# Graph attention, linear attention and a mixture of experts in one kernel: edge tables prepared during the load of x, a shorter node pass, and the linear attention spread over the edge loop

## The diff under test

- Edge tables: destinations, sources and edge features are loaded first, the weights go to ACT's queue, and x follows. The arithmetic of the tables stands on DVE, PE and ACT beside the load of x and its statistics.
- Node pass: written out for 50 tiles. Keys are computed transposed, two tiles at a time, and only their maximum is kept; the values are left out, and no keys or values are kept on the chip. The transposed rows go to a table in device memory (xnT_table) instead of to xnT. The buffers for xnTs, hrow and wrow hold two tiles each and there are four of a kind; one of the two casts of the three-part split goes to ACT. The initial state is stored in pieces during the pass.
- Linear attention: each step of the edge loop takes one "slot". In 50 steps this is one tile of keys and values (with the exponentials and one product for the context, summed on DVE), then 5 steps fold, and in 50 steps one tile of xn times Wmix is added to X. The products stand where 7 of the 15 keep_busy products stood, in the bank of the sums; the four before the messages now wait until DVE has read it. The rows come back from xnT_table, a pair of tiles a load. The bias goes in with a product of one row instead of an addition to all of X.

The diff, cut to its core (the table arithmetic on DVE is moved as it was):

```diff
+PT = 2 * T
+PB = 4
+PAIR_DMAS = 5
+OWN = 3
+INIT_TILES = 4
...
+        xnTs = [xs, lent[:, rows_at:rows_at + KC * PT].rearrange("p (k e) -> p k e", k=KC),
+                more_xs[:, 0, :, :], more_xs[:, 1, :, :]]
+        hrows = [hrow[:, 0, :, :], hrow[:, 1, :, :], more_hrow[:, 0, :, :], more_hrow[:, 1, :, :]]
+        wrows = [wrow[:, 0, :, :], wrow[:, 1, :, :]]
+        wrows += [more_wrow[:, n, :].bitcast(BF16).rearrange("p (b f) -> p b f", b=2) for n in range(2)]
+        taken = 0
+        xn4 = lent[0:T, win_at:win_at + 4 * D].rearrange("p (b f) -> p b f", b=4)
...
+        FIRST_USE = {"kv": 0, "last": NT, "fold": NT + 1, "mix": NT + 5}
+        FOLDS = 4
+        sbank = bank[6]
+
+        def use_of(slot):
+
+            return FIRST_USE[slot[0]] + slot[1]
+
+        def steps_of(eng, pair):
+
+            pair(0, ("kv", 0), ("kv", 1))
+            with eng.Fori(1, SL - 1) as i:
+                pair(i, ("kv", 2 * i), ("kv", 2 * i + 1))
+            pair(SL - 1, ("kv", NT - 2), ("kv", NT - 1))
+            pair(SL, ("last", 0), ("fold", 0))
+            pair(SL + 1, ("fold", 1), ("fold", 2))
+            pair(SL + 2, ("fold", 3), None)
+            with eng.Fori(SL + 3, 2 * SL + 2) as i:
+                pair(i, ("mix", 2 * i - 2 * SL - 6), ("mix", 2 * i - 2 * SL - 5))
+            pair(2 * SL + 2, ("mix", NT - 2), ("mix", NT - 1))
+            pair(2 * SL + 3, None, None)
...
+            sp.dma_start(nat_dst[:, :].bitcast(I32), dst.rearrange("(g e) -> g e", e=GE)).then_inc(f_nat[0], 16)
+            sp.dma_start(nat_src[:, :].bitcast(I32), src.rearrange("(g e) -> g e", e=GE)).then_inc(f_nat[2], 16)
+            sp.wait_ge(s_const, FIRST)
+            sp.dma_start(nat_next[0:G - 1, :], dst.rearrange("(g e) -> g e", e=GE)[1:G, 0:1]).then_inc(f_nat[1], 16)
+            sp.dma_start(nat_ea[:, :], edge_attr_3.rearrange("(g e) c -> g (e c)", e=GE)).then_inc(f_nat[3], 16)
+            sp.wait_ge(s_wload, WEIGHT_LOADS * 16)
...
-            with sp.Fori(0, NT // 2) as i:
-                for par in range(2):
-                    t = 2 * i + par
-                    node_rows = node_table[bass.ds(t * T, T), :]
-                    window_rows = window_table[bass.ds(t * T, T), :]
-                    sp.wait_ge(s_hrow, t + 3)
+            sp.wait_ge(s_init, 2)
+            for half in range(2):
+                sp.dma_start(window_table[N:N + 2 * T, half * NP * HD // 2:(half + 1) * NP * HD // 2]
+                             .rearrange("(t p) c -> p t c", p=T),
+                             zhalf[:, :].unsqueeze(1).broadcast_to([T, 2, NP * HD // 2])).then_inc(f_pad, 16)
+            sp.wait_ge(f_natd, NAT_STEPS)
+            sp.dma_start(loc_table, nat_loc16[:, 0:GE]).then_inc(f_tab, 16)
+            sp.dma_start(break_table, nat_new[:, :]).then_inc(f_tab, 16)
+
+            state_tiles = state_table.rearrange("(t p) c -> p t c", p=T)
+            for q in range(SL):
+                node_rows = node_table[q * PT:(q + 1) * PT, :].rearrange("(b p) c -> p b c", p=T)
+                window_rows = window_table[q * PT:(q + 1) * PT, :].rearrange("(b p) c -> p b c", p=T)
+                sp.wait_ge(s_hrow, 2 * q + 2)
+                for rows in SPLIT:
+                    sp.dma_start(node_rows[rows, :, :], hrows[q % PB][rows, :, :]).then_inc(s_pair[q % PB], 16)
+                sp.wait_ge(s_xnTs, 2 * q + 2)
+                sp.dma_start(xnT_table[:, :, q * PT:(q + 1) * PT], xnTs[q % PB]).then_inc(s_pair[q % PB], 16)
+                sp.wait_ge(s_wp, 2 * q + 2)
+                sp.wait_ge(s_wb, 2 * q + 2)
+                sp.wait_ge(s_wd, 2 * q + 2)
+                for rows in SPLIT:
+                    sp.dma_start(window_rows[rows, :, :], wrows[q % PB][rows, :, :]).then_inc(s_pair[q % PB], 16)
+                if q % 2 == 0:
+                    part = slice(q // 2 * INIT_TILES, (q // 2 + 1) * INIT_TILES)
                     for rows in SPLIT:
-                        sp.dma_start(node_rows[rows, :], hrow[rows, par, :]).then_inc(s_hst[par], 16)
-                    sp.wait_ge(s_wv, 4 * t + 12)
-                    for rows in SPLIT:
-                        sp.dma_start(window_rows[rows, :],
-                                     wrow[rows, par, :, :].rearrange("p n f -> p (n f)")).then_inc(f_wst[par], 16)
-
-            sp.wait_ge(s_init, 2)
-            for rows in SPLIT:
-                sp.dma_start(state_table.rearrange("(t p) c -> p t c", p=T)[rows, :, :],
-                             init_row[rows, :].unsqueeze(1).broadcast_to([rows.stop - rows.start, NT + 2, SR])
-                             ).then_inc(s_initst, 16)
+                        sp.dma_start(state_tiles[rows, part, :],
+                                     init_row[rows, :].unsqueeze(1).broadcast_to([rows.stop - rows.start, INIT_TILES, SR])
+                                     ).then_inc(s_initst, 16)
...
+                sp.wait_ge(m_sw, FIRST_USE[kind] + 2 * s)
+                sp.dma_start(xs, xnT_table[:, :, bass.ds(s * PT, PT)]).then_inc(m_xl, 16)
...
-                    po.wait_ge(s_xnTs, t + 3)
-                    po.tensor_copy(xnT[:, :, bass.ds(t * T, T)], xnTs[:, par, :, :]).then_inc(s_xnTr, 1)
-
-            po.wait_ge(s_xnTr, NT + 2)
-            po.wait_ge(s_rows, NT + 2)
-            with po.Fori(0, NT // 2) as i:
-                po.wait_ge(s_mix, 2 * i + 1)
-                po.tensor_copy(xnTs[:, 0, :, :], xnT[:, :, bass.ds(2 * T * i, T)]).then_inc(s_stage[0], 1)
-
-            for par in range(2):
-                po.wait_ge(s_hst[par], NT // 2 * 16 * SPLITS)
-            po.wait_ge(s_initst, 16 * SPLITS)
+            for n in range(PB):
+                po.wait_ge(s_pair[n], pairs_out(n))
...
-            with pe.Fori(0, NT // 10) as i:
-                for j in range(10):
-                    if j % 5 == 0:
-                        pe.wait_ge(s_kexp, 2 * i + j // 5 + 1)
-                    k_exp = kexp[:, j // 5, j % 5, :]
-                    v_rows = KV[:, bass.ds(10 * i + j, 1), QK:2 * QK].rearrange("p a f -> p (a f)")
-                    pe.matmul(bank[6][:, 0:QK], k_exp, v_rows, start=False, stop=False)
-                    pe.matmul(bank[7][:, 0:1], k_exp, onescol[:, :], start=False, stop=False).then_inc(s_ctx, 1)
-            pe.matmul(bank[6][:, 0:QK], zrow[:, :], zrow[:, :], start=False, stop=True)
...
-                    pe.wait_ge(s_stage[par], i + 1)
-                    pe.wait_ge(s_mixed, t + 1)
-                    for k in range(KC):
-                        mm = pe.matmul(bank[par][0:T, 0:D], xnTs[:, par, k, :], Wmix[:, k, :],
-                                       start=(k == 0), stop=(k == KC - 1))
-                    mm.then_inc(s_mix, 1)
...
+            def turn(t):
+                pe.wait_ge(s_xn, t + 1)
+                if t >= 2:
+                    pe.wait_ge(s_xnTs, t - 1)
+                for k in range(KC):
+                    mm = pe.transpose(bank[t % 2][:, k * T:(k + 1) * T], xn4[:, t % 4, k * K:(k + 1) * K], ident[0:T, 0:T])
+                mm.then_inc(s_xnT, 1)
+
+            def node_rows(t):
+                pe.wait_ge(s_xnTs, t + 1)
+                if t >= 4:
+                    pe.wait_ge(s_hrow, t - 3)
+                for k in range(KC):
+                    mm = pe.matmul(bank[2 + t % 4][0:T, 0:HR], xnTs[t // 2 % PB][:, k, t % 2 * T:(t % 2 + 1) * T],
+                                   Wnode[:, k, :], start=(k == 0), stop=(k == KC - 1))
+                mm.then_inc(s_rows, 1)
+
+            def keys(q):
+                if q >= 2:
+                    pe.wait_ge(s_kr, q - 1)
+                for k in range(KC):
+                    mm = pe.matmul(bank[6 + q % 2][:, 0:PT], Wqkv[:, k, QK:2 * QK], xnTs[q % PB][:, k, :],
+                                   start=(k == 0), stop=(k == KC - 1))
+                mm.then_inc(s_kt, 1)
+
+            turn(0)
+            for t in range(NT):
+                if t + 1 < NT:
+                    turn(t + 1)
+                node_rows(t)
+                if t % 2:
+                    keys(t // 2)
...
+            def context():
+                return pe.matmul(sbank[:, 0:QK + 1], kx, vx, start=True, stop=True)
+
+            def keys_values(b, k):
+                mm = pe.matmul(sbank[0:T, 2 * QK:4 * QK], xs[:, k, b * T:(b + 1) * T], Wqkv[:, k, QK:3 * QK],
+                               start=(k == 0), stop=False)
+                if k == KC - 1:
+                    mm = pe.matmul(sbank[0:T, 2 * QK:3 * QK], ones[0:1, 0:T], nkmax[:, :], start=False, stop=True)
+                return mm
+
+            def mix_rows(b, k):
...
+            def attend(slot, b, chunk):
+
+                kind, n = slot
+                if chunk == 1:
+                    pe.wait_ge(m_sr, use_of(slot) + 1)
+                    if kind == "kv" and not (isinstance(n, int) and n == 0):
+                        pe.wait_ge(m_ke, n)
+                        pe.wait_ge(m_kv, n)
+                        context()
+                    if kind == "last":
```

(253 more changed lines are left out.)

536 lines of the change are left out of this document (243 added, 293 removed).

## The program it belongs to

```python
xn = _layernorm(x, axis=-1)
x = x + gnn(xn, ...) + mix(xn[None], W_qkv, W_out, b_out)[0]
x = x + ffn(_layernorm(x)[None], ...)[0]

# gnn
h = (x @ W.T).reshape(n, H, D)
alpha = einsum(h[src], a_src) + einsum(h[dst], a_dst) + sum(relu(edge_attr @ edge_W.T + edge_b) * h[dst])
alpha = where(alpha >= 0, alpha, 0.2 * alpha)
ex = exp(alpha - segment_max(alpha, dst)[dst])
attn = ex / max(segment_sum(ex, dst)[dst], 1e-10)
out = segment_sum(h[src] * attn, dst) + bias

# mix (4 heads of 32)
q, k, v = split(xn @ W_qkv)
k = softmax(k, over all nodes);  context = k^T v;  out = (context applied to q * 32**-0.5) @ W_out + b_out
```

## The kernel as it stood

| | |
|---|---|
| time, median of 3 | 3453.57 us (3450.79 to 3460.13) |
| the profiled execution's own time, and its span | 3449.88 us, 3448.1 us |
| busy PE / DVE / ACT / POOL | 2808.5 (81%) / 2659.3 (77%) / 1743.9 (51%) / 2102.9 (61%) us |
| chain that ended last, by engine | PE 34%, DVE 22%, issue 17%, POOL 11%, DMA 7%, ACT 5% |
| DMA | 400.76 MB moved, mean 116 GB/s |

### Profiler output for the unedited kernel

How to read it: one execution, slowest core, us unless ns; L and a number is a source line. 1 busy time by engine, 2 the same in 40 slices (tenths; PEclk the granted TensorE clock), 3 DMA queues, 4 the chain that set the end, 5 groups by cost and what they waited for, 6 DMA issues and landing times.

```text
span 3448.1 us, 64307 instructions
## 1 busy us (share of the span) xinstructions
PE 2808.5 (81%) x12128; PEld 1772.2 (51%) x12128; DVE 2659.3 (77%) x5850; ACT 1743.9 (51%) x4487; POOL 2102.9 (61%) x1786
## 2 busy tenths in 40 slices
PE   3786388888888888888888888888888888279998
PEld 2574144544444444444444454444444445278887
DVE  6846588888889888888888888888888888634445
ACT  1322465555556555555556555555655555034443
POOL 1101578887888787888887888888888886300000
PEclk9968599999999999999999899999999989569999
DMA  5351455555555555555555555555555553300000
GB/s 128 117 146 48 123 140 135 136 137 136 133 137 139 136 137 135 137 137 135 136 136 138 131 139 135 138 132 138 137 137 132 137 136 96 81 25 18 18 18 21
DMA packets 388395, 400.76 MB, mean 116 GB/s; under 512 B 189978, under 2 KB 321637, under 8 KB 387929
## 3 DMA queue, kind: packets, MB, share of 16 engines
q0 software_dynamic: 211200, 226.32, 27.2%
q1 hardware_dynamic: 177169, 174.16, 18.9%
HBM read 348.04 MB, written 50.44 MB: 116 GB/s over the span
## 4 chain that ended last, share of the span: by engine, by line
PE 34%; DVE 22%; issue 17%; POOL 11%; DMA 7%; ACT 5%; DVEq 1%; SPq 1%; ACTq 0%; POOLq 0%
POOL shared L777 11%; PE bank L1028 9%; DMA shared<-node_table,src_g 5%; DVE early L1569 4%; DVE shared L1643 3%; PE encP L978 3%; PE bank L988 3%; DVE early L1563 3%; ACT early L1205 3%; PE hdP L1117 2%; PE bank L1117 2%; PE encP L1106 2%; PE hdP L1106 2%; PE bank L1031 2%; PE encP L920 1%
## 5 line engine op out<-in xcount | busy, mean ns | idle before, releaser
L777 POOL DMA_INDIRECT shared<-node_table,src_g x1650 | 2029.0, 1230 | 533.4 <-issue 474.5
L1028 PE MATMUL bank<-shared 125*128 125x264 f32 x3300 | 912.4, 417 | 92.9 <-DVE shared L1643 89.6
L1563 DVE TENSOR_TENSOR early<-early,hdP 125x528 f32<-125x528 f32 x880 | 585.6, 665 | 269.1 <-ACT early L1205 267.8
L1205 ACT ACTIVATE early<-encP 125x528 f32<-125x528 f32 x880 | 507.6, 577 | 539.1 <-PE encP L978 537.2
L1028 PEld LDWEIGHTS bank<-shared 125*128 125x128 f32 x3300 | 619.2, 201 | 311.8 <-DVE shared L1643 210.6
L1569 DVE TENSOR_REDUCE early<-early 125x16 f32<-125x528 f32 x880 | 581.1, 660 | 0.0
L1212 ACT ACTIVATE shared<-iota_w,xnT 125x128 f32<-125x128 f32 x1650 | 534.8, 389 | 0.0
L1643 DVE TENSOR_TENSOR shared<-shared,bank 125x768 f32<-125x768 f32 x550 | 518.8, 944 | 0.3 <-ACT bank L1241 0.3
L978 PE MATMUL encP<-WencP,xnT 21*125 21x264 bf16 x1650 | 381.1, 307 | 149.8 <-ACT early L1205 97.6
L988 PE MATMUL bank<-identb 128*128 128x512 bf16 x1650 | 460.8, 414 | 0.4 <-ACT early L1225 0.4
L982 PE MATMUL hdP<-xnT,MT_mem 126*125 126x264 bf16 x1650 | 391.7, 315 | 0.0
(11 more groups left out here) (300 smaller groups left out, 3101.3 us busy)
## 6 DMA issues: line engine op xcount, KB each, us to landing
xnT<-loc_table SPq DMA_DIRECT2D x110, 461.4 KB
xnT<-window_table SPq DMA_DIRECT2D x550, 65.0 KB
shared<-node_table,src_g POOLq DMA_INDIRECT x1650
state_table<-early SPq DMA_DIRECT2D x110, 132.0 KB, 4.9
window_table<-early SPq DMA_DIRECT2D x50, 173.2 KB
early<-break_table SPq DMA_DIRECT2D x110, 62.5 KB
state_table<-MT_mem SPq DMA_DIRECT2D x1, 6188.0 KB
node_table<-early SPq DMA_DIRECT2D x50, 119.0 KB
```

The source lines that it names most:

```text
L777: po.indirect_dma_start(out=Gr[:, par, j, :], out_offset=None, in_=node_table, in_offset=bass.IndirectOffsetOnAxis(ap=src_g[:, par, j:j + ...
L1028: mm = pe.matmul(sums[:, 0:HD], M[:, py, j, :], Gr[:, py, j, 0:HD], start=(j == 0), stop=False)
L1205: ac.activation(er[:, u % 2, 0:count, :], encP[0:T, 0:count, 0:HD], ACT.Relu).then_inc(f_relu, 1)
L1563: ve.tensor_tensor(pr[:, u % 2, 0:count, :], er[:, u % 2, 0:count, :], hdP[0:T, 2 * (u % 2):2 * (u % 2) + count, 0:HD], ALU.mult).then_inc ...
```

## Timing with the edit

Faster: a run takes 2.8% less time than it did.

| | before | after |
|---|---|---|
| time, median | 3452.53 us (3450.79 to 3460.13) | 3358.07 us (3355.63 to 3365.89) |
| ratio, with its 95% interval | | 0.9724 (0.9704 to 0.9744) |
| span of the profiled execution | 3448.1 us | 3354.0 us |

The page of the changed kernel: busy time, then the granted clock and the DMA share in 40 slices of 83.9 us.

The account below looks back on a forecast made before the run. Barely overlapping stages precede the edge loop, where DVE and PE are each busy 86%. From 3453.6 us, 180 came off for an earlier loop start and 55 went on for a longer loop: 3329, predicted as 3330 us, range 3270 to 3400.

Parts of the forecast that it names:

- The main cause: Ahead of the edge loop: 120.5 us of linear attention and 74.3 us of tables leave the serial row; loop begins 180 us earlier.
- hand-over to the loop: Between node pass and edge loop: last stores and first gathers take 10 us, so the loop begins at about 215 us.
- The start of the node pass: Load stage: table arithmetic sharing DVE with statistics, and 4 MB more loaded ahead of x, give about 85 us, 34 later.
- The node pass was put at 120 us: Node pass: DVE would allow 2.0 us a tile, but stores need about 4.1 us a pair; 2.4 us a tile taken.
- The loop's price: Edge loop: 35 us of DVE additions plus 20 us for ACT's work and the shared bank, 55 us longer in all.
- the prediction's reason for ACT: Edge loop: exponential and copy ahead of the next encoding, with the shared-bank wait, cost 0.4 us in half the steps, 20 us.
- Its rule for DVE: Edge loop: added sums cost their durations, about 276 ns in 50 key-value steps and 421 ns in 50 mixing steps, 35 us.
- the new products cost PE little: Edge loop: the slots' products take the place of unread ones, costing PE little; no separate time was added.
- The strongest way to slower: Edge loop: shared bank chains PE, ACT, DVE, 2 us more in 105 steps; node pass 2.9 us a tile; 3540 us; slower 0.04.

## Review

### Why the prediction was right, and where its terms were off

The prediction forecast 3330 us, a loop that begins 180 us earlier and costs 55 us more. The measured time was 3358.07 us against 3452.53, a ratio of 0.9724. In the traces the loop begins 163.5 us earlier (231.0 instead of 394.5 us), it takes 64.1 us longer, and what is behind it 5.0 us longer.

**The main cause is the one forecast.** Linear attention and edge tables stood one behind the other ahead of the loop, 120.5 and 74.3 us. With the linear attention taken out of the loop altogether, and all ahead of it as changed, the kernel took 3287.85 us against 3447.49 us before: the new stages ahead of the loop are worth 160 us. The linear attention spread over the loop gives 64 us of it back. In the trace the 163.5 us are made up thus: 194.8 us of stages gone (the old hand-over at their end with them), 26.6 us off the node pass (148.1 to 121.5 us), 41.0 us back because the pass begins later, and 16.9 us back for the hand-over to the loop. No run moved the tables or the linear attention alone.

**The start of the node pass was put at 85 us and was 92.6 us.** DVE was busy 92% of the 42.6 us ahead of it, as forecast. What was missing from the sum is one transfer issue of 26.4 us on ACT's queue, behind which the rest of the weights had to wait. DVE needed these weights in the middle of its table arithmetic and stood idle 5.85 us for them. With the edge features loaded behind the weights this issue took 9.8 us, the idle time was gone, and the pass began at 85.0 us.

**The node pass was put at 120 us, limited by its stores, and took 121.5 us** (92.6 to 214.1 us, when the last store has landed). DMA share was 0.91 at 268 GB/s in its second half, DVE busy 62%; in its first 32 us PE was the busier, 90% at a DMA share of 0.69. The reasoning from bytes a pair of tiles gave the right total. The hand-over to the loop was put at 10 us and took 17 us (214.1 to 231.0 us): behind the last store come POOL's start values (2.15 us), a row of issues on SP and a landing of 3.37 us. These two terms, 7.6 and 6.9 us, with 1.5 us of the pass, are the 16 us between 215 and 231 us.

**The loop's price was near, its reason only half right.** The prediction summed the durations of DVE's additions (35 us), estimated 20 us for ACT's exponential and copy, which stand ahead of an encoding that DVE waits for, and for the shared bank, and put the new products at next to nothing. The runs divide the 64 us thus. The slots' products, with the waits for them, cost 14.1 us against the loop without slots (one profiled execution of each, while the times of one kernel lie 5 to 26 us apart). The work of ACT and DVE costs 47.2 us more. The remaining 2.8 us lie between the loop without slots and the loop before.

Yet the 47.2 us are not the amount of that work. Moving DVE's addition of 0.41 us ahead of one product and reduction cut the mixing steps from 23.43 to 22.95 us, and with it went a wait of 0.80 us on TensorE. Moving ACT's exponential and copy (0.28 and 0.27 us) behind the next encoding cut the steps with keys and values from 23.80 to 23.19 us. The two moves took 18.3 and 28.7 us off the loop; they were not run together. So the prediction's reason for ACT, its place ahead of the encoding, is confirmed. Its rule for DVE, that an addition costs its duration, is the step that failed, in the mixing steps at least: the size came out about right (0.48 us for 0.41) where TensorE waited for the addition, and at the other place the step was back at the level without it (22.95 and 22.93 us). The place of DVE's addition in the steps with keys and values was not varied.

**Nearly all of the price is paid in steps with TensorE at 1.2 GHz.** The prediction had no term for the clock. Steps at 2.4 GHz throughout take 21.9 to 22.0 us in the changed kernel, with the whole slot in them, and the same in the kernel before. But only 8 of 100 steps are of that kind, few to read a mean from, where 59 were. Steps with a stretch at 1.2 GHz are shorter than before (23.8 and 23.7 instead of 24.5 and 24.6 us), but there are 92 of them instead of 41. These counts and means account for 60 of the 64 us. They come from one profiled execution of each, but the mean granted clock of all executions goes the same way: 0.900 to 0.913 before, 0.879 to 0.891 changed, 0.904 to 0.922 without slots. With no slots there were 46 such steps, with the slots' products alone 74, with all work 92; moving DVE's addition brought the mixing ones from 43 to 37, moving ACT's work those with keys and values from 49 to 40. So "the new products cost PE little" missed that they came with more steps at 1.2 GHz.

**The strongest way to slower did not come about.** The fear was that the shared bank would tie PE, ACT and DVE together at 2 us a step, over 200 us. PE does wait there for DVE, 0.75 to 0.80 us in every step, but the whole loop grew by 64 us. A kernel without the linear attention that kept only the order of PE behind DVE took 3289.52 us against 3287.85 without it; PE never had to wait in it, so it doesn't tell what the wait is worth.

**What stays open.** Whether the 1.2 GHz stretches lengthen the steps, or longer waits on PE bring the stretches about, or both, was not separated: no run kept the work and changed the clock alone. The amount of time at 1.2 GHz alone does not set the step: a mixing step takes 23.15 us with 3.1 us of it before, and 22.95 us with 4.4 us when DVE's addition is moved. A run that filled PE's idle time in the same bank was not tried, since PE would write there while DVE reads. The 5.0 us behind the loop are there without the linear attention too (525.0 us against 520.7 before); their cause was not looked into.

### What to carry to other kernels

Work hidden in a loop is priced by its place in each engine's queue: put an instruction that waits for another engine behind everything that is ready and wanted elsewhere. Here moving two ACT instructions of 0.28 us took 0.61 us off a step, and moving one of DVE's of 0.41 us took 0.48 us off. Sort the steps of such a loop by the granted clock before pricing anything: at 2.4 GHz the added work cost nothing that could be seen, and the mean over all steps hid it. When a run is to test a wait, check in its trace that the engine really waited. Serial stages ahead of a long loop are worth moving even where the loop's engines are busy 86%: 160 us came off and 64 us went back. Where loads are put on two queues, look at the duration of the issues themselves: the chain of waits showed one of 26.4 us that no sum of bytes had in it.

### What the runs showed of the hardware

- An issue of a 1 KB load on ACT's queue, behind one of 3 KB in single elements, held the queue for 26.4 us while 2.4 MB of edge features were being loaded, and for 9.8 us with the edge features moved behind; 1.6 MB of edge indices were loaded ahead of it in both.
- Edge-loop steps at 2.4 GHz throughout took 21.8 to 22.0 us on average in the kernel before, in the changed kernel, without slots, and with DVE's addition or ACT's work moved (22.4 us in 12 steps with the slots' products but without the work of ACT and DVE); steps with a stretch at 1.2 GHz took 23.3 to 24.8 us on average.
- With seven unread bf16 products of 512 columns (1.67 us) replaced by the float32 products of a slot with keys and values (1.66 us), half clock rose from 3.4 us a step with no slots to 4.2 us with the products but without the work of ACT and DVE, and the steps that had any from 23 to 38 of 50. The waits that came with these products changed too.
- Stores of rows of 1.0 to 1.6 KB, 1.2 MB for a pair of tiles, ran at 266 to 268 GB/s with a DMA share of 0.90 to 0.91.
